# The attention product and its sum in two halves of 128x512 a group

### What does this kernel compute?

```python
def _node_scores(h, W, att):
    t = jnp.tanh((h @ W).reshape(h.shape[0], HEADS, DIM))
    return jnp.einsum('mhd,hd->mh', t, att)
...
    for l in range(L_LAYERS):
        x = ent
        h = _layernorm(x, ln_gamma[l], ln_beta[l])
        s_h = _node_scores(h, W_h[l], att_h[l])
        s_t = _node_scores(h, W_t[l], att_t[l])
        s_r = _node_scores(relation_embed, W_r[l], att_r[l])
        scores = jax.nn.leaky_relu(s_h[src] + s_t[dst] + s_r[edge_type])
        w = _segment_softmax(scores, src, n)
```

### Which lines change?

The product over 128x1024 becomes two products over 128x512, and so does the sum; each half raises the semaphore, so the counts waited for double. Both products are issued before the first sum, and the first product still waits for both halves of tanh.

```diff
                     if g >= 2:
-                        act.wait_ge(s_prod, g - 1)
+                        act.wait_ge(s_prod, 2 * (g - 1))
...
                 dve.wait_ge(s_th, 2 * (g + 1))
                 if g:
-                    dve.wait_ge(s_four, g)
-                nc.vector.tensor_tensor(prod[:, :, :], th[:, g % 2, :, :],
-                                        bcast(att[:, :, :].rearrange("p n d -> p (n d)"), 1, GR), ALU.mult).then_inc(s_prod, 1)
-                dve.wait_ge(s_prod, g + 1)
+                    dve.wait_ge(s_four, 2 * g)
+                for cut in (slice(0, 2), slice(2, 4)):
+                    nc.vector.tensor_tensor(prod[:, cut, :], th[:, g % 2, cut, :],
+                                            bcast(att[:, :, :].rearrange("p n d -> p (n d)"), 1, 2), ALU.mult).then_inc(s_prod, 1)
                 st.wait()
-                nc.vector.tensor_reduce(s4[:, :, :], prod[:, :, :].rearrange("p g (q d) -> p g q d", d=D),
-                                        AX.X, ALU.add).then_inc(s_four, 1)
-                dve.wait_ge(s_four, g + 1)
+                for half, cut in enumerate((slice(0, 2), slice(2, 4))):
+                    dve.wait_ge(s_prod, 2 * g + half + 1)
+                    nc.vector.tensor_reduce(s4[:, cut, :], prod[:, cut, :].rearrange("p g (q d) -> p g q d", d=D),
+                                            AX.X, ALU.add).then_inc(s_four, 1)
+                dve.wait_ge(s_four, 2 * (g + 1))
```

### What did one profiled run look like?

How to read it: one execution, slowest core, us unless ns; L and a number is a source line. 1 busy time by engine, 2 the same in 40 slices (tenths; PEclk the granted TensorE clock), 3 DMA queues, 4 the chain that set the end, 5 groups by cost and what they waited for, 6 DMA issues and landing times. The chain is left out here.

```text
span 7769.1 us, 60081 instructions
## 1 busy us (share of the span) xinstructions
PE 2861.9 (37%) x12038; PEld 1991.4 (26%) x12038; DVE 4031.2 (52%) x12504; ACT 2784.4 (36%) x8973; POOL 4683.6 (60%) x4550
## 2 busy tenths in 40 slices
PE   2599598543451032244440122330000024885000
PEld 1244444343440022244430122330000023553000
DVE  7455355495665532385665422563331144777267
ACT  3365355484332322263333322350000034443046
POOL 6666677776774777407766677127677721774710
PEclk9999799765555555565555555665555556887555
DMA  4100511492222322382213322672221154221133
GB/s 161 29 27 27 214 38 36 101 231 58 49 48 62 88 49 48 107 260 44 48 43 84 73 47 48 200 226 49 44 43 36 35 156 143 50 51 33 47 144 127
DMA packets 597131, 661.01 MB, mean 85 GB/s; under 512 B 370160, under 2 KB 439058, under 8 KB 596764
## 3 DMA queue, kind: packets, MB, share of 16 engines
q1 hardware_dynamic: 451660, 501.94, 20.2%
q0 software_dynamic: 145104, 155.24, 11.3%
HBM read 363.35 MB, written 302.63 MB: 86 GB/s over the span
## 5 line engine op out<-in xcount | busy, mean ns | idle before, releaser
L2127 POOL DMA_INDIRECT step_rows<-EG,ptrS x784 | 794.4, 1013 | 248.2 <-issue 198.7
L740 PE MATMUL spline_psV<-spline_Wr,spline_scaled 128*128 128x320 f32 (+1 forms) x2352 | 809.4, 471 | 0.0
L1759 POOL DMA_INDIRECT pair<-HH,tabS_src x392 | 466.5, 1190 | 413.5 <-POOLq L75 294.6
L2208 DVE SCALAR_TENSOR_TENSOR step_rows<-pair,step_rows 128x256 f32<-128x256 f32 x392 | 149.2, 422 | 894.4 <-DMA step_rows<-EG,ptrS 894.4
L763 ACT ACTIVATE spline_tmp<-spline_psV,hat 128x64 f32<-128x64 f32 x1960 | 423.5, 338 | 409.2 <-PE spline_psV L740 409.2
L2183 ACT ACTIVATE step_share<-step_run,rz 128x64 f32<-128x64 f32 x1568 | 394.1, 335 | 411.0 <-DVE step_run L2222 411.0
L2410 DVE SCALAR_TENSOR_TENSOR deg_run<-deg_run,tabD_keep,deg_rows 128x64 f32<-128x64 f32 x585 | 167.6, 287 | 684.0 <-DMA deg_rows<-EG,ptrD 508.4
L687 POOL DMA_INDIRECT byD<-spline_run,tabD_endown x392 | 389.2, 993 | 176.0 <-issue 101.8
L740 PEld LDWEIGHTS spline_psV<-spline_Wr,spline_scaled 128*128 128x128 f32 (+1 forms) x2352 | 389.2, 191 | 353.6 <-issue 229.7
L2355 POOL DMA_INDIRECT deg_rows<-EG,ptrD x392 | 400.4, 1021 | 124.0 <-issue 119.0
L2136 POOL DMA_INDIRECT byS<-step_res,tabS_endown x392 | 395.9, 1010 | 119.5 <-issue 119.5
(11 more groups left out here) (658 smaller groups left out, 10091.4 us busy)
## 6 DMA issues: line engine op xcount, KB each, us to landing
EG<-att_share SPq DMA_DIRECT2D x98, 256.0 KB, 2.3
EG<-step_share SPq DMA_DIRECT2D x98, 256.0 KB, 2.2
byD<-sort_z SPq DMA_DIRECT2D x25, 528.0 KB
hidden_agg<-byD SPq DMA_DIRECT2D x25, 528.0 KB, 7.4
H<-hidden_hrow SPq DMA_DIRECT2D x25, 528.0 KB, 6.6
HH<-nfirst_rout SPq DMA_DIRECT2D x25, 528.0 KB, 2.9
HH<-nent_rout SPq DMA_DIRECT2D x25, 528.0 KB, 4.4
runs<-spline_run SPq DMA_DIRECT2D x98, 132.0 KB, 1.7
```

Of the source, the lines that this page charges most:

```text
L740: ins = nc.tensor.matmul(psV[q % 2][:, j, 0:K * D], scaled[0:k, g % 2, c, t * P:(t + 1) * P], Wr[0:k, c, :, :].rearrange("k b o -> k (b o) ...
L1759: nc.gpsimd.indirect_dma_start(out=pair[:, at, 0:ROW], out_offset=None, in_=HH[:, :], in_offset=bass.IndirectOffsetOnAxis(ap=srcS[:, at:at ...
L2127: nc.gpsimd.indirect_dma_start(out=rows[:, r, t, :], out_offset=None, in_=EG[:, :], in_offset=bass.IndirectOffsetOnAxis(ap=ptrS[:, at:at + ...
```

### How long did it take before?

| what | value |
|---|---|
| time, median of 3 | 7743.26 us (7741.16 to 7757.35) |
| the profiled execution | 7770.87 us, span 7769.1 us |
| GpSimd busy | 4683.6 us (60%) |
| VectorE busy | 4031.2 us (52%) |
| ScalarE busy | 2784.4 us (36%) |
| TensorE busy, matmul | 2861.9 us (37%) |

### Faster or slower?

New time over old: 0.9956, so close to no change.

The median of 20 runs of the changed kernel is 7716.95 us (7702.39 to 7748.61); 20 runs of the kernel before, the three of the table among them, have a median of 7752.69 us (7741.16 to 7772.39). The ratio is 0.9956 with a 95% interval of 0.9945 to 0.9967: 34 us less (7752.69 x 0.0044), between 26 and 43.

The account below looks back on a forecast made before the run. GpSimd's gathers were taken to set the pace in the two attention score stages (98 groups). A gain of 52 us from shorter waits, less 10 us for new collisions, gave 7701 us, range 7684 to 7730.

Parts of the forecast that it names:

- GpSimd sets the pace, and VectorE's extra work is absorbed: Attention score stages: GpSimd waits for nobody; two added VectorE instructions, 0.15 to 0.25 us a group, fit VectorE's 4.0 us idle.
- The gather is let in between the halves: Score-stage product: the first half releases the held gather about 0.57 us after the start instead of 1.10.
- 0.53 us of the wait goes in each group, 52 us: Score stages: of about 0.71 us gather wait a group, 0.53 us goes; over 98 groups 52 us.
- 10 us are lost to new collisions: Score stages: GpSimd runs earlier, later gathers may meet the reduces or 128x256 products; 10 us taken off the gain.
- The rival, that VectorE passes straight from one half to the next: Score-stage product: wait grows 0.07 us, new collisions cost 0.27 us a group, together 33 us: 7776 us; chance of slower 0.02.

### Why was the prediction right?

**The main cause.** One gather in eight on GpSimd could not begin while VectorE multiplied two tiles from SBUF (the memory of the kernel's tiles; PSUM is the one that TensorE's results go to); with the product halved it begins after the first half. In the changed kernel such a gather that started 0.07 us into the product took 1.49 us and so went on 0.56 us after the product's start; before, one that started 0.34 us into it took 1.76 us and went on at 1.10 us. Summed over both score stages, gathers lost 70.9 us in the product before and 29.9 us after. GpSimd issues gathers there with some 0.30 us between them and sets the pace: the gathers took 44.9 us less and the stages shrank by 45.1 us. The kernel's time fell from 7752.69 to 7716.95 us, ratio 0.9956 (0.9945 to 0.9967). Three more runs show that it is this: the product alone in halves gave 7717.68 us against 7748.83 beside it, the sum alone in halves gave 7755.09, and the undivided product that reads tanh from PSUM gave 7697.39, with no gather held in it at all.

The Trainium skill, SBUF — State Buffer, section "Who interferes with whom", says that a VectorE instruction with two SBUF inputs contends with a GpSimd instruction that reads SBUF, and that tensor_reduce never contends on trn2. The traces agree: 1.76 us for the gather with both inputs in SBUF, 1.00 us with one in PSUM, and 1.00 us for a gather that starts within the reduce. The same section of the Trainium skill tells of a probe in which tensor_tensor did not stall a DMA; here it does stall one that GpSimd issues, by 0.76 us in the group shown. The indirect gather reads its indices from SBUF; that this read is what waits was not tried.

**"GpSimd sets the pace, and VectorE's extra work is absorbed": right.** Product and sum went from 239.7 to 252.1 us busy, 0.13 us a group (a little less than the 0.15 to 0.25 that were estimated), out of an idle time of 4.0 us a group that is still 3.5 us. With the product in quarters VectorE works still more, and the stages are 19.9 us shorter than with the product alone in halves (7696.68 against 7717.68 us in all).

**"The gather is let in between the halves": right.** This was read from a single collision in the step stage, and it held: 72 gathers that were held in a first half went on 0.56 to 0.57 us after its start, where 0.57 was forecast. With the product in quarters no gather takes over 1.22 us.

**"0.53 us of the wait goes in each group, 52 us": the size was off.** It took for granted that the gather would still start some 0.34 us into the product. In most groups it now starts 0.05 to 0.14 us into it and waits nearly the whole first half: 54 of the 98 groups still lose over 0.4 us, 21 lose less, and 23 lose nothing. In 18 of these the gather just gets in ahead of the product, in one it starts after the release, and in four no gather is left to start. On average 29.9 / 98 = 0.31 us a group is still lost instead of the 0.18 us that was forecast (0.71 - 0.53), so 0.42 us went, 41.0 us in all. In a group of the first score stage that was followed in both traces, the place moved because the last gather's rows land later (2.74 us after its start instead of 2.56) and two holdups of 0.03 and 0.05 us ahead of the collision vanished. Why the rows land later was not tried.

**"10 us are lost to new collisions": wrong in sign.** All that the two stages' gathers took above 1.00 us each fell from 78.0 to 34.1 us, so the holdups outside the product fell from 7.1 (78.0 - 70.9) to 4.2 us (34.1 - 29.9). New collisions do come, but others go: before, 6.5 of the 7.1 us were lost within VectorE's running sum (L1884), now 3.9 of the 4.2 within the product of rows and exponents (L1874). With tanh in PSUM they come to 12.8 us, 5.7 more than before. That the two errors nearly cancel, 41.0 + 2.9 = 44 us against a forecast of 42, is luck.

**The rival, that VectorE passes straight from one half to the next, no gather gets in between and the kernel takes 7776 us:** it fell, since the held gathers go on 0.56 us after the product's start, before its second half is done.

**What is left open.** Of the 45 us in the stages the medians show 36, and the interval of the ratio allows 26 to 43. In the two profiled executions 42.0 us arrive between the first gather of the first score stage and the end. The time ahead of that stage, which the change doesn't touch, varied by 37.5 us over the profiled executions of six kernels (before, changed and four others), more than enough for the difference; a cost of a few microseconds elsewhere is neither shown nor ruled out.

### What carries over to other kernels?

Where GpSimd issues indirect gathers back to back and sets the pace, look for gathers that take longer than their fellows, and for the VectorE instruction that runs at their start. If it reads two SBUF tiles, put one of them into PSUM or cut the instruction: here 128x1024 in one, two and four pieces cost the gathers 70.9, 31.8 and 5.2 us, and 0.0 with tanh in PSUM. The kernel took 7696.68 us with four pieces and 7697.39 us with tanh in PSUM, so here either will do. VectorE's own idle time pays for the cuts, as long as it has some: with two pieces 3.5 of 4.0 us a group were left.

### What was not expected of the hardware?

It matters a great deal who comes first. In the kernel before, the two gathers that start 0.04 us after the product's recorded start aren't held; the product gives way instead, and by little. Timeline of the kernel before, VectorE and then GpSimd, a group where the gather got in first and one where it came 0.08 us after:

```profile
2098.00 1.30 DVE L1842 TENSOR_TENSOR att_prod<-att_th,att_att 128x1024 f32<-128x1024 f32 x1 [4.07 <-ACT att_th L1824]
2119.24 1.22 DVE L1842 TENSOR_TENSOR att_prod<-att_th,att_att 128x1024 f32<-128x1024 f32 x1 [2.85 <-ACT att_th L1824]
...
2098.04 0.99 POOL L1759 DMA_INDIRECT pair<-HH,tabS_src  x1 [0.31 <-issue]
2119.32 2.01 POOL L1759 DMA_INDIRECT pair<-HH,tabS_src  x1 [0.30 <-issue]
```

0.04 us after the start the gather takes 0.99 us and the product 1.30 instead of 1.23; 0.08 us after it the gather takes 2.01 us. The Trainium skill, SBUF — State Buffer, section "SBUF: two separate sides", says that whichever of the two starts first holds the ports they share for its whole instruction. When the product is first, the trace agrees but for some 0.13 us: the gather went on 1.10 us into a product of 1.23 us. When the gather is first, it doesn't: a gather of 0.99 us cost the product only 0.07 us, and in 66 groups of the kernel before, where a gather was already running when the product started, the product took 1.23 us as ever.

The gather's rows landing 0.18 us later in the changed kernel was not expected either; it was steady (median 2.57 and 2.56 us in the two stages before, 2.74 and 2.72 after), and it helps decide how much of the first half the gather has to wait for. Over the traces of the six kernels it goes with the pace of the gathers: 2.5 to 2.6 us where a group of eight takes 11.1 to 11.2 us, 2.7 us at 10.7 to 10.8, and 2.8 to 2.9 us at 10.5 to 10.6. What causes it was not tried.
